# Contiguous projection weights, earlier requests for magnitude pieces, and query rotation sums on GpSimd in an eight-core transformer layer

**Trace summary.** How to read it: one execution, slowest core, us unless ns; L and a number is a source line. 1 busy time by engine, 2 the same in 40 slices (tenths; PEclk the granted TensorE clock), 3 DMA queues, 4 the chain that set the end, 5 groups by cost and what they waited for, 6 DMA issues and landing times.

```text
span 3210.2 us, 42676 instructions; the slowest of 8 cores (3185.7 to 3210.2 us)
## 1 busy us (share of the span) xinstructions
PE 2751.1 (86%) x15684; PEld 1469.9 (46%) x15960; DVE 1377.5 (43%) x2438; ACT 903.1 (28%) x1430; POOL 24.7 (1%) x45
## 2 busy tenths in 40 slices
PE   0244366788899999899999999999999999988999
PEld 0223233677778544444444444444444444433444
DVE  2334544788899533433333334444444341051000
ACT  1223443677788565322212221000000000000000
POOL 0000000000000000000000000000000000000000
PEclk9776678899999999999999999999999999998999
DMA  8322212666766498654445553344433274484332
GB/s 179 116 94 79 79 53 51 147 135 153 159 143 148 171 326 316 231 175 164 165 166 177 177 177 107 127 136 138 136 126 126 88 267 138 133 260 138 135 128 84
DMA packets 112923, 485.60 MB, mean 151 GB/s; under 512 B 14144, under 2 KB 39376, under 8 KB 78928
## 3 DMA queue, kind: packets, MB, share of 16 engines
q1 hardware_dynamic: 65328, 332.88, 30.8%
q10 hardware_dynamic: 35456, 102.77, 9.1%
q0 software_dynamic: 11936, 47.20, 8.5%
HBM read 473.38 MB, written 56.62 MB: 165 GB/s over the span
## 4 chain that ended last, share of the span: by engine, by line
PE 68%; DMA 13%; issue 6%; DVE 6%; ACT 5%; SPq 0%; ACTq 0%; DVEq 0%
PE PS L661 38%; PE PS L673 17%; DMA arena<-ffn_w 12%; PE PS L560 4%; PE PS L485 2%; PE PS L573 2%; PE PS L585 2%; PE PS L622 1%; PE PS L503 1%; ACT arena L715 1%; DVE bst L1006 1%; ACT arena L906 1%; DMA x_mid<-arena 1%; DVE arena L1182 1%; ACT arena L918 1%
## 5 line engine op out<-in xcount | busy, mean ns | idle before, releaser
L661 PE MATMUL PS<-arena 128*128 128x512 bf16 x5519 | 1211.2, 379 | 10.9 <-DVE arena L1278 5.0
L661 PEld LDWEIGHTS PS<-arena 128*128 128x128 bf16 x5632 | 551.4, 98 | 670.0 <-issue 6.9
L673 PE MATMUL PS<-arena 128*128 128x512 bf16 x2760 | 611.3, 381 | 32.0 <-DVE arena L1338 18.4
L673 PEld LDWEIGHTS PS<-arena 128*128 128x128 bf16 x2816 | 276.4, 98 | 366.8 <-issue 38.0
L1315 DVE TENSOR_TENSOR arena<-arena,PS 128x1024 bf16<-128x1024 f32 x88 | 107.5, 1222 | 713.8 <-PE PS L661 713.8
L940 ACT ACTIVATE arena<-PS 128x1024 f32<-128x1024 f32 x88 | 90.0, 1023 | 1028.5 <-PE PS L661 1028.5
L1278 DVE SCALAR_TENSOR_TENSOR arena<-arena,thr 128x2048 bf16<-128x2048 f32 (+1 forms) x154 | 315.2, 2047 | 16.8 <-DVE arena L1274 0.9
L560 PE MATMUL PS<-arena 128*128 128x256 bf16 x2048 | 251.2, 277 | 0.2 <-issue 0.2
L1182 DVE CUSTOM_DVE_ANT_0 arena<-PS,arena,sinkb 128x640 f32<-128x640 f32 x256 | 238.9, 938 | 0.3 <-issue 0.3
L439 PE MATMUL PS<-idn,arena 128*128 128x128 bf16 x320 | 38.1, 300 | 221.3 <-ACT arena L751 103.5
L847 ACT ACTIVATE arena<-arena,negm 128x641 bf16<-128x641 f32 x256 | 211.3, 829 | 54.9 <-DVE negm L1182 54.3
(11 more groups left out here) (96 smaller groups left out, 1800.0 us busy)
## 6 DMA issues: line engine op xcount, KB each, us to landing
arena<-ffn_w SPq DMA_DIRECT2D x210, 1024.0 KB, 6.9
arena<-ffn_w SPq DMA_DIRECT2D x108, 512.0 KB, 5.3
arena<-hid_mid ACTq DMA_DIRECT2D x32, 1408.0 KB, 8.2
arena<-h SPq DMA_DIRECT2D x36, 1024.0 KB, 6.0
arena<-out_w POOLq DMA_DIRECT2D x32, 1024.0 KB, 10.3
hid_mid<-arena ACTq DMA_DIRECT2D x88, 256.0 KB, 5.3
x_mid<-arena ACTq DMA_DIRECT2D x16, 1024.0 KB, 6.7
arena<-x_mid SPq DMA_DIRECT2D x32, 512.0 KB, 5.7
```

The costliest lines, as they stand in the source:

```text
L661: m = e.matmul(K.PS[:, pc:pc + 512], K.bf(wq + kc * 128, 128), K.bf(F_LN2T + kc * RT + hf * 1024 + nn * 512, 512), start=(kc == 0), stop=( ...
L673: return e.matmul(K.PS[:, i * 512:(i + 1) * 512], K.bf(F_LN2T + c // 11 * F_PIECE + c % 11 * 512 + i // 2 * 128, 128), K.bf(w3_slot(g // 4 ...
```

**Old kernel.**

| what | us |
|---|---|
| time, median of 3 runs | 3526.3 |
| the 3 runs | 3217.19, 3526.3, 3552.79 |
| the profiled execution's own time | 3212.15 |
| its span, slowest core | 3210.2 |
| busy in the span: TensorE / VectorE / ScalarE / GpSimd | 2751.1 / 1377.5 / 903.1 / 24.7 |

**Reference program.**

```python
# b=2, t=8192, hidden 2048; 16 heads of 128 share one k and one v head; window 512
x = L0_attn_h
hn = layernorm(x)
q = (hn @ wq_comp @ wq_up).reshape(b, t, 16, 128).transpose(0, 2, 1, 3)
q = rmsnorm(partial_rope(q, cos, sin), q_norm_w)      # first 64 of 128 elements are rotated:
k = rmsnorm(partial_rope(hn @ wk, cos, sin), k_norm_w)  # r1 = x1*cos - x2*sin, r2 = x1*sin + x2*cos
v = hn @ wv
scores = einsum('bhtd,bsd->bhts', q, k) / sqrt(128)   # causal, 512 wide, plus a sink logit
attn = einsum('bhts,bsd->bhtd', softmax(scores with sink), v)
x = x + grouped(attn, out_w1) @ out_w2                # 4 groups, 512 -> 2048 each
def quantize(w):
    gamma = mean(abs(w))
    return clip(round(w / (gamma + 1e-8)), -1, 1)
def bitlinear(y, w): return y @ quantize(w).T
hn = layernorm(x)
x = x + bitlinear(sigmoid(bitlinear(hn, w1)) * bitlinear(hn, w2), w3)   # inner size 5632
```

**Change tried.** The host lays the four projection weights out so that each partition's data is contiguous, and wk and wv are one tensor; they come in three transfers instead of four. In the first stage hidden tiles up to the eleventh are asked for with no piece between them, two pieces follow, and from then on each piece is asked for two steps ahead. The piece sums leave the loops ahead of the queries, and one is made in each of the 16 query steps; the first stage handles 16 pieces instead of 20, the attention stage 72 half pieces instead of 64, nine in 16 pairs instead of eight. GpSimd makes the subtraction and the addition of each query rotation, VectorE keeps the four products; the product tiles have two buffers in place of one, and the squares one in place of two.

```diff
 O_H, O_LNB, O_LNT, O_Q1T = 32768, 40960, 45056, 53248
-O_ROT, O_QR, O_SQ = 57344, 59392, 61440
+O_ROT, O_QR, O_SQ = (57344, 63488), 59392, 61440
 O_WQC, O_WK, O_WV, O_WQU = 65536, 73728, 75776, 77824
...
-G1, G2, G3 = 20, 32, 36
+G1, G2, G3 = 16, 36, 36
 GCOL1, GCOL = 2 * NW - G1, G1 + 2 * G2 + G3
...
+    def weight_in(n):
+        if n >= 2:
+            e.wait_ge(K.s_gp1, n - 1)
+        e.dma_start(out=K.f32(O_GP1 + n % 2 * 4096, 2048),
+                    in_=K.gamma_chunk(n)).then_inc(K.d_gam[n % 2], 16)
+
...
                 ).then_inc(K.d_tab, 16)
-    for u in range(NSRC):
-        if u + 2 < NSRC:
-            hidden_in(u + 2)
-        if u >= 2:
-            e.wait_ge(K.s_gp1, u - 1)
-        e.dma_start(out=K.f32(O_GP1 + u % 2 * 4096, 2048),
-                    in_=K.gamma_chunk(u)).then_inc(K.d_gam[u % 2], 16)
+    for u in range(2, 11):
+        hidden_in(u)
+    weight_in(0)
+    weight_in(1)
+    for j in range(NT):
+        if j + 11 < NSRC:
+            hidden_in(j + 11)
+        if j + 2 < G1:
+            weight_in(j + 2)
...
             e.wait_ge(K.s_gp2, n)
-        if n in (5, 9, 13):
-            mask_in((n - 1) // 4 + 1)
+        if n in (5, 10, 14):
+            mask_in(n // 5 + 1 if n < 14 else 4)
         e.dma_start(out=K.f32(O_GP2, 1024),
...
 def gpsimd_program(e, K):
-    e.dma_start(out=K.bf(O_WK, 2048).rearrange("p (c q) -> p c q", q=128),
-                in_=K.wk_in.rearrange("(c p) o -> p c o", p=128)
-                ).then_inc(K.d_wk, 16)
-    e.dma_start(out=K.bf(O_WV, 2048).rearrange("p (c q) -> p c q", q=128),
-                in_=K.wv_in.rearrange("(c p) o -> p c o", p=128)
-                ).then_inc(K.d_wv, 16)
-    e.dma_start(out=K.bf(O_WQC, 8192).rearrange("p (c q) -> p c q", q=512),
-                in_=K.wqc_in.rearrange("(c p) o -> p c o", p=128)
-                ).then_inc(K.d_wqc, 16)
+    e.dma_start(out=K.bf(O_WK, 4096), in_=K.wkv_in).then_inc(K.d_wkv, 16)
+    e.dma_start(out=K.bf(O_WQC, 8192), in_=K.wqc_in).then_inc(K.d_wqc, 16)
     e.dma_start(out=K.sinkb[:],
...
                 ).then_inc(K.d_sink, 16)
-    e.dma_start(out=K.bf(O_WQU, 8192).rearrange("p (c q) -> p c q", q=2048),
-                in_=K.wqu_in.rearrange("(c p) o -> p c o", p=128)
-                ).then_inc(K.d_wqu, 16)
+    e.dma_start(out=K.bf(O_WQU, 8192), in_=K.wqu_in).then_inc(K.d_wqu, 16)
...
-    e.wait_ge(K.s_kv, NKV)
-    left(0)
-    right(0)
+    for j in range(NT):
+        for hf in range(2):
+            n = 2 * j + hf
+            t = [K.f32(O_ROT[hf] + i * 512, 256)
+                 .rearrange("p (k q) -> p k q", q=32) for i in range(4)]
+            dst = (K.bf(O_QR + hf * 1024, 1024)
+                   .rearrange("p (c q) -> p c q", q=128))
+            e.wait_ge(K.s_qrope, n + 1)
+            if j:
+                e.wait_ge(K.s_pt, PTI["q", j - 1, hf] + 1)
+            e.tensor_tensor(out=dst[:, :, 0:32], in0=t[0], in1=t[1],
+                            op=ALU.subtract)
+            e.tensor_tensor(out=dst[:, :, 32:64], in0=t[2], in1=t[3],
+                            op=ALU.add).then_inc(K.s_qrot, 1)
+        if j == 11:
+            e.wait_ge(K.s_kv, NKV)
+            left(0)
+            right(0)
     e.wait_ge(K.s_q, 2 * NT)
...
         e.wait_ge(K.s_qrope, n + 1)
-        if n >= 2:
-            e.wait_ge(K.s_red, n - 1)
-        e.activation(out=K.f32(O_SQ + hf * 2048, 1024)
+        if n:
+            e.wait_ge(K.s_red, n)
+        e.activation(out=K.f32(O_SQ, 1024)
                      .rearrange("p (c q) -> p c q", q=128),
...
             exponent(2 * m + 1)
-        if m % 2 == 0 and m // 2 < 2 * G2:
-            n = m // 2
+        if m < NPAIR and m * 9 // 16 != (m + 1) * 9 // 16:
+            n = m * 9 // 16
             gp = K.f32(O_GP2, 1024)
...
     tab = K.f32(O_TAB, NSRC * 64).rearrange("p (t s q) -> p t s q", s=2, q=32)
-    rot = [K.f32(O_ROT + i * 512, 256) for i in range(4)]
-
-    def rope(ps, n, c, s, dst, sem):
-
-        t = [v[:, 0:n * 32].rearrange("p (k q) -> p k q", q=32) for v in rot]
+    def rotated(hf, n):
+        return [K.f32(O_ROT[hf] + i * 512, n * 32)
+                .rearrange("p (k q) -> p k q", q=32) for i in range(4)]
+
+    def products(t, ps, c, s, sem):
+
         x1, x2 = ps[:, :, 0:32], ps[:, :, 32:64]
-        settle()
         step(e.tensor_tensor(out=t[0], in0=x1, in1=c, op=ALU.mult))
...
                         ).then_inc(sem, 1)
-        settle()
-        step(e.tensor_tensor(out=dst[:, :, 0:32], in0=t[0], in1=t[1],
-                             op=ALU.subtract))
-        return t
...
             e.wait_ge(K.s_qrot, 8 * (b - 1))
-        t = rope(K.bank(2 + n % 2).rearrange("p (c q) -> p c q", q=128), 4,
+        t = rotated(0, 4)
+        products(t, K.bank(2 + n % 2).rearrange("p (c q) -> p c q", q=128),
                  tab[:, 4 * b:4 * b + 4, 0, :],
-                 tab[:, 4 * b:4 * b + 4, 1, :], krot, K.s_krope)
+                 tab[:, 4 * b:4 * b + 4, 1, :], K.s_krope)
         e.wait_ge(K.s_krope, b + 1)
+        step(e.tensor_tensor(out=krot[:, :, 0:32], in0=t[0], in1=t[1],
+                             op=ALU.subtract))
         step(e.tensor_tensor(out=krot[:, :, 32:64], in0=t[2], in1=t[3],
...
         s = tab[:, 4 + j, 1, :].unsqueeze(1).broadcast_to([128, 8, 32])
-        if j:
-            e.wait_ge(K.s_pt, PTI["q", j - 1, hf] + 1)
-        if n:
-            e.wait_ge(K.s_qrot, n)
-        dst = (K.bf(O_QR + hf * 1024, 1024)
-               .rearrange("p (c q) -> p c q", q=128))
-        t = rope(ps, 8, c, s, dst, K.s_qrope)
-        e.wait_ge(K.s_qrope, n + 1)
-        e.tensor_tensor(out=dst[:, :, 32:64], in0=t[2], in1=t[3], op=ALU.add
-                        ).then_inc(K.s_qrot, 1)
+        if n >= 2:
+            e.wait_ge(K.s_qrot, n - 1)
+            e.wait_ge(K.s_qrope, n - 1)
+        if hf == 0 and j % 4 == 0:
+            settle()
+        products(rotated(hf, 8), ps, c, s, K.s_qrope)
...
         e.tensor_reduce(out=K.nrs[:, j * 16 + hf * 8:j * 16 + hf * 8 + 8],
-                        in_=K.f32(O_SQ + hf * 2048, 1024)
+                        in_=K.f32(O_SQ, 1024)
                         .rearrange("p (c q) -> p c q", q=128), axis=AX,
...
         x_scale(u)
-        magnitude(u)
     k_rope(0)
...
         x_scale(u)
-        magnitude(u)
     k_rope(1)
...
                 x_moments(j + 11)
-            magnitude(j + 10)
+        magnitude(j)
         if j % 4 == 3 and j < NT - 1:
...
                                L0_attn_sink_logit))
+    wqc = asf(wqc.reshape(NKC, 128, QC).transpose(1, 0, 2)).reshape(128, -1)
+    wqu = asf(wqu.reshape(4, 128, D).transpose(1, 0, 2)).reshape(128, -1)
+    wkv = np.concatenate([w.reshape(NKC, 128, HD).transpose(1, 0, 2)
+                          .reshape(128, -1) for w in (wk, wv)], axis=1)
     ow1 = asf(asf(L0_attn_out_w1).reshape(4, QC, NKC, 128)
...
```

More of the change, by code:

```diff
@@ L123, in __init__ @@
         self.h_in = din("h", [RT + HALO, D])
[L124 to L127, removed]
+        self.wqc_in = din("wq_comp", [128, NKC * QC])
+        self.wqu_in = din("wq_up", [128, 4 * D])
+        self.wkv_in = din("wkv", [128, 2 * NKC * HD])
         self.qnw_ap = din("q_norm_w", [HD, 1])
@@ L182, in __init__ @@
                                               sem("d_tab"))
-        self.d_wk, self.d_wv = sem("d_wk"), sem("d_wv")
+        self.d_wkv = sem("d_wkv")
         self.d_wqc, self.d_wqu = sem("d_wqc"), sem("d_wqu")
@@ L470, in block @@
                 e.wait_ge(K.s_kvev, n - 1)
-            if n < 2:
-                e.wait_ge(K.d_wv if i else K.d_wk, 16)
+            if n == 0:
+                e.wait_ge(K.d_wkv, 16)
             if n == 4:
@@ L1437 @@
         in_maps.append({
-            "h": hs, "wq_comp": wqc, "wq_up": wqu, "wk": wk, "wv": wv,
+            "h": hs, "wq_comp": wqc, "wq_up": wqu, "wkv": wkv,
             "q_norm_w": qnw.reshape(HD, 1), "k_norm_w": knw.reshape(HD, 1),
```

**Estimate beforehand.** No engine was full in the first stage; a ring of moments, normalisation and a late-requested magnitude piece set its pace. 3212 − 165 (first stage) + 20 (attention) = 3067 us, range 3015 to 3130.

**After the run.** Change in run time: -0.96%.

The changed kernel takes 3188.76 us (median of 7 runs, lowest 3177.33); in 7 runs the kernel before takes 3221.11 us. Some executions of either kernel are several per cent longer, with half of the cores at a lower granted clock, and the ratios here are taken without them: 0.9904, with a 95% interval of 0.9876 to 0.9933. That is a gain of about 1%, clear of noise, where 4.5% was forecast. The profiled execution took 3177.33 us, its slowest core 3175.8 us.

A forecast was written before the change was run, and what follows sets the result against it.

The forecast's parts named there:

- 165 us won in the first stage: First stage, up to attention's start: it should end near 400 us instead of 568.68, 165 us earlier.
- 20 us given back in attention: Attention: eight more half pieces, some in neighbouring pairs through one buffer, were priced at a loss of 20 us.
- nothing later: Stages after attention: they were forecast to stay as they were.
- 4.4 us for a pair: Attention: a pair of heads was taken at about 4.4 us, against over 5 us for the load of a piece.
- its strongest way to the other side: Front gains only 60 us, 18 neighbouring pieces stall attention 9.7 us each: about 3327 us; chance of slower 0.02.
- The row at 568.68 us: End of the first stage in the kernel before, taken as attention's request for its first magnitude piece.
- the first query was forecast at 120 us: Ahead of the queries: with ten pieces out of those loops, the first query comes at about 120 us instead of 217.76.
- about 6 us for a hidden tile: Ahead of the queries: loops run at the hidden tiles' pace, about 6 us per 1 MB alone, slower beside 5 MB of weights.
- The query loop was forecast at 275 to 280 us: Query loop: ten steps of about 13 us, six of 11.5 us, some 75 us for three blocks of projections; before, 351 us.
- a step with a tile, forecast at 13 us: Query loop: VectorE's products, row sums, moments and reduction, 10.8 us, plus some 2.5 us waiting on the one squares buffer.
- one without, forecast at 11.5: Query loop: each of the six steps without a hidden tile was put at 11.5 us.
- The price of the sums taken from VectorE: Query loop: the four sums taken from VectorE were held to be worth only 1.6 us a step.

**Why the prediction was wrong.**

The forecast was 3067 us: 165 us won in the first stage, 20 us given back in attention, nothing later. Measured in the profiled executions: 123.4 won, 85.5 given back, 3.5 lost later. Both main mechanisms that it named acted, the pieces out of the first stage's way and the pieces in neighbouring pairs; the sizes of both were off, and one loss inside the first stage, the weights' new layout, had no term. 41.6 + 65.5 + 3.5 is 110.6 us, and 3067 + 110.6 is 3177.6 beside the 3177.33 us of the profiled execution.

The main cause of the small gain is that attention lost most of it. The change puts nine magnitude pieces into 16 pairs of heads instead of eight, so in every 16 pairs two pieces come one pair after their neighbour, through one buffer. ScalarE reaches such a piece before it has landed: sixteen waits, 58.1 us, out of the 85.5 us that attention lost. ScalarE's account closes the 85.5 us: waits for pieces 102.1 instead of 45.5 us (+56.6), the wait ahead of the first exponential, most of it for the first mask, 19.6 instead of 7.4 (+12.2), busy time 416.4 instead of 403.1 (+13.3, eight more sums of 1.24 among it), some 3 us elsewhere. TensorE's clock adds little: its mean fell from 0.95 to 0.91 in attention and TensorE was busy 469.4 instead of 456.6 us, but ScalarE's waits for TensorE grew by only 2 us. With the pieces in every second pair again and four left for a later stage, attention took 519.8 us, at a clock of 0.94, and the kernel 3111.32 us, 3.65% below the kernel before.

The step that failed there: the forecast took 4.4 us for a pair and 20 us for eight more pieces, as if waits were taken up by slack. No row has the 4.4 us: with all its waits the stage before took 513.5 us for 128 pairs, 4.0 each, and its timeline shows mostly 6.8 to 7.1 us from piece to piece, two pairs, where nothing was waited for: a pair is 3.5 us. A piece's round is a landing of 5.4 us, a sum of 1.24 us and the hand-overs, together nearly the 7 us of two pairs and twice one pair. There was hardly any slack to give: already before, sixteen of the 64 pieces had been waited for at two pairs' distance. The danger itself was in the forecast, as its strongest way to the other side (neighbouring pieces that stall attention, 9.7 us each); the measured price was 3.6 us each, close to the difference between a round of 7 us and a pair of 3.5, and that was not worked out. (The row at 568.68 us that the forecast took for the request of attention's first piece is that of its first mask; the piece was asked for at 569.76, and the sum does not hang on it.)

In the first stage the first query was forecast at 120 us and came at 165.8. The step "about 6 us for a hidden tile" read the time of a load as the pace of the loop. The pace was 10.6 us, since VectorE, already in the kernel before, took the moments of tile u+1 ahead of the scale of tile u: one buffer is freed only when the other's tile has landed, and the two buffers act as one. With only these two steps exchanged a tile took 5.7 us, the first query came at 125.9 us and the kernel took 3142.3 us. The second part is the weight layout, to which the forecast gave no price. With contiguous transfers the last weight landed at 45 us, and the first hidden tile at 44.7 instead of 17.1 us. With the old layout alone put back, the last weight landed at about 62 us and the first tile at 16.9; the first query came 12.5 us sooner and the kernel took 3168.62 us. So the new layout cost time. The Trainium skill, page "DMA: Bandwidth & Descriptors", section "Queues, rings and completion order", says that each DMA engine takes turns between queues and finishes a whole packet before it switches. By that rule larger packets on one queue leave the other a smaller share; the trace agrees in direction (6,752 packets against 464 for the same 5.25 MB, and a first tile that landed 27.8 us earlier with the small ones), but no run here shows the switching itself.

The query loop was forecast at 275 to 280 us and took 276.7, and its terms hold within some 2 us: outside the blocks of projections a step with a tile, forecast at 13 us, took 12.6 to 13.6 from row sum to row sum, and one without, forecast at 11.5, took 9.4 to 11.8. The price of the sums taken from VectorE, 1.6 us a step or 25.6 us in 16 steps, was right too: with them back on VectorE the loop took 24.0 us longer. The other 47.4 of the 71.4 us won in the loop fit the waits for pieces there, 75.4 us before and none after, but no run takes them apart. The sums pay although GpSimd is slower at them, 728 ns against 417: the chain of waits runs through VectorE's products and row sums in every step, and through nothing on GpSimd. The Trainium skill, page "GPSIMD Engine Reference", section "3. Performance versus the Vector engine", puts a two-input operation at about twice VectorE's time; the trace shows 1.75 times.

Open: why the first mask took 16.0 us to land, where it took 3.8 before. The traces suggest the output weights: two loads of 1 MB had been asked for 8.8 us ahead of it and took 9.9 and 16.8 us to land, where before they had been asked for 12.7 us ahead and took 8.4 and 14.8. No run tests it. Open too is whether every second pair, the old layout and the exchanged steps add up; that combination was not tried.

**What to carry to other kernels.**

When a background load has one buffer, compare its whole round (landing, use, request) with the time between two uses at the shortest spacing that the schedule makes, not with the mean spacing: nine in 16 is hardly more than eight in 16, but it puts two uses side by side. Time taken out of one stage by moving work to a later one has to be priced at the engine that runs in order there, waits included. And two buffers give overlap only if the instruction that frees the older one does not stand, in some engine's program, behind one that waits for the newer.

**What the runs showed of the hardware.**

With 5.25 MB of weights on GpSimd's queue in 464 packets, a 1 MB load that SyncE's queue asked for at about the same time landed after 41.8 us; with the same bytes in 6,752 packets it landed after 14.0. Here the landing of a load depended on how its neighbours were laid out; packet size and number of transfers were not varied apart. GpSimd's 128 x 256 subtraction took 728 ns beside VectorE's 417.
